# Where in a state step TensorE gathers a state's products, in a selective-scan kernel with three scans a state

**Profile.** How to read it: one execution, slowest core, us unless ns; L and a number is a source line. 1 busy time by engine, 2 the same in 40 slices (tenths; PEclk the granted TensorE clock), 3 DMA queues, 4 the chain that set the end, 5 groups by cost and what they waited for, 6 DMA issues and landing times. The chain is left out here.

```text
span 699.7 us, 10500 instructions; the slowest of 8 cores (697.0 to 699.7 us)
## 1 busy us (share of the span) xinstructions
PE 615.4 (88%) x3651; PEld 498.5 (71%) x3651; DVE 518.0 (74%) x842; ACT 395.9 (57%) x801; POOL 407.5 (58%) x286
## 2 busy tenths in 40 slices
PE   9997789679878978896776769789999999999997
PEld 6674566457556755664555646679999999999997
DVE  6698999999999999999989995595444334343344
ACT  2767666876787679668766664545134124133143
POOL 3299899879897988998799883486000000000000
PEclk9999899999999999999866689989999999999999
DMA  8364533223434544344566710400000000000000
GB/s 185 59 136 94 121 106 110 92 83 103 102 93 81 105 98 106 79 110 95 153 137 144 131 37 1 101 1 2 1 14 1 14 14 1 14 14 1 14 10 18
DMA packets 38692, 48.64 MB, mean 70 GB/s; under 512 B 7152, under 2 KB 37872, under 8 KB 38384
## 3 DMA queue, kind: packets, MB, share of 16 engines
q1 hardware_dynamic: 35520, 44.36, 28.6%
q10 hardware_dynamic: 3120, 3.62, 1.8%
HBM read 45.90 MB, written 2.06 MB: 69 GB/s over the span
## 5 line engine op out<-in xcount | busy, mean ns | idle before, releaser
L921 POOL TENSOR_TENSOR drive<-du,brow 128x1152 f32<-128x1152 f32 x95 | 251.8, 2651 | 9.3 <-DVE du L1039 9.3
L1028 DVE TENSOR_TENSOR_SCAN hst<-far,drive 128x385 f32<-128x385 f32 x192 | 175.0, 943 | 5.2 <-ACT far L716 4.9
L716 ACT ACTIVATE far<-delta,aneg 128x384 f32<-128x384 f32 x192 | 111.0, 585 | 57.6 <-DVE hst L1028 55.2
L502 PE MATMUL gather<-ident,prod 128*128 128x128 f32 x864 | 123.6, 294 | 9.4 <-ACT gather L716 9.4
L502 PEld LDWEIGHTS gather<-ident,prod 128*128 128x128 f32 x864 | 110.5, 153 | 22.0 <-issue 14.5
L1337 POOL TENSOR_SCALAR trs<-tmv 96x3 f32<-96x3 f32 x16 | 7.5, 467 | 194.3 <-DVE tmv L1702 193.8
L896 POOL TENSOR_TENSOR prod<-hst,crow 128x384 f32<-128x384 f32 x96 | 89.6, 933 | 36.2 <-DVE hst L1028 18.8
L497 PE MATMUL cps<-low,pick_r 128*128 128x384 f32 x96 | 52.1, 542 | 57.1 <-DVE prod L1012 56.8
L1012 DVE TENSOR_TENSOR prod<-hst,cps 128x768 f32<-128x768 f32 x96 | 89.1, 928 | 6.5 <-issue 4.1
L1025 DVE TENSOR_TENSOR_SCAN hst<-gather,carry,drive 128x384 f32<-128x384 f32 x80 | 79.7, 996 | 5.6 <-PE gather L502 5.6
L497 PEld LDWEIGHTS cps<-low,pick_r 128*128 128x128 f32 x96 | 19.1, 199 | 88.7 <-DVE prod L1012 83.3
(11 more groups left out here) (244 smaller groups left out, 1276.7 us busy)
## 6 DMA issues: line engine op xcount, KB each, us to landing
brow<-rows_dram SPq DMA_DIRECT2D x96, 192.0 KB, 3.9
crow<-crows_dram SPq DMA_DIRECT2D x96, 192.0 KB, 4.4
out_dram<-x_a SPq DMA_DIRECT2D x8, 144.0 KB, 1.8
weights<-wmm_dram ACTq DMA_DIRECT2D x1, 1024.0 KB, 7.7
weights<-wkt_dram ACTq DMA_DIRECT2D x1, 1024.0 KB, 9.5
x_a<-x_dram SPq DMA_DIRECT2D x1, 936.0 KB, 8.0
out_dram<-x_b SPq DMA_DIRECT2D x8, 72.0 KB, 2.0
weights<-wmt_dram ACTq DMA_DIRECT2D x1, 512.0 KB, 6.9
```

The source lines that it names most:

```text
L502: return nc.tensor.matmul(gather_flat[:, bass.ts(b, P)], src[:, b % ND, bass.ts(b // ND, P)], ident[:], is_transpose=True, start=(s == 0 a ...
L716: nc.scalar.activation(decay[m], delta[:, par, m, :], ACT.Exp, scale=aneg[:, m, s:s + 1]).then_inc(decayed.sem, 1)
L921: nc.gpsimd.tensor_tensor(drive[:, t % RING, :, 1:], du[:], brow[:, t % RING, :].unsqueeze(1).broadcast_to([P, ND, TC]), ALU.mult).then_in ...
L1028: nc.vector.tensor_tensor_scan(hst[:, s % RING, m, :], far[:, m // 2, 0:1 + TC], drive[:, s % RING, m, :], 0.0, ALU.mult, ALU.add).then_in ...
```

**Starting point.**

| what | before |
| --- | --- |
| time, median of 3 runs | 701.84 us (701.66 to 702.05) |
| the profiled execution's own time | 701.54 us |
| its span on the slowest core (core 5) | 699.7 us |
| spans of the eight cores | 697.0 to 699.7 us |
| granted TensorE clock, cores | 0.946 to 0.951 |
| PE busy | 615.4 us (88%) |
| DVE busy | 518.0 us (74%) |
| ACT busy | 395.9 us (57%) |
| POOL busy | 407.5 us (58%) |
| DVE scans of blocks 0 and 2, L1028, 192 | 175.0 us, idle before them 5.2 us |
| DVE scans of block 1, L1025, 80 | 79.7 us, idle before them 5.6 us, by PE gather L502 |
| DVE product with C, L1012, 96 | 89.1 us, idle before it 6.5 us |
| PE gather transposes, L502, 864 | 123.6 us, idle before them 9.4 us, by ACT gather L716 |

**Reference program.**

```python
def _selective_scan(u, delta, A, Bp, Cp, D_param):
    deltaA = jnp.exp(delta[..., None] * A)
    deltaBu = (delta * u)[..., None] * Bp[:, :, None, :]
    ...
    def step(h, abc):
        a_t, b_t, c_t = abc
        h = a_t * h + b_t
        y = jnp.einsum('bds,bs->bd', h, c_t)
        return (h, y)
    ...
    return jnp.moveaxis(ys, 0, 1) + u * D_param
...
xz = jnp.einsum('bhwc,oc->bhwo', x_hwc, in_proj_w)
...                       # depthwise 3x3 convolution, silu, x_proj, dt_proj, softplus
y = _selective_scan(x_flat, delta, A, Bp, Cp, D_param)
...                       # layernorm over channels, times silu(z), out_proj, fuse, instance norm
```

**Change tried.** On TensorE, in the loop over the state steps, the calls of `gather_up` move from behind `spread_c` to the end of the step, behind all of the step's pieces of other work. In the last stage, where no scans are left (`n.off == NS`), the two calls stay where they were. No other engine's program changes.

```diff
@@ def emit(n, par) of TensorE
                         spread_c(n, s, par)
                     if A and s == 6:
                         x_proj(n)
-                    if O and s < 2:
+                    if n.off == NS and s < 2:
                         gather_up(n.shift(-1), ST - 2 + s, (n, s))
-                    if S and s == 8:
-                        gather_up(n, "ud", (n, s))
-                    if S and s >= 2:
-                        gather_up(n, s - 2, (n, s))
                     if n.off == NS and s == 2:
                         pe.wait_ge(zpre_set.sem, zpre_set.after(n.shift(-1), "1"))
                         warm_up(10, win_a)
@@
                         out(n, s - 14)
                     if n.off == NS and s == 14:
                         out_of_last(n)
+                    if O and n.off < NS and s < 2:
+                        gather_up(n.shift(-1), ST - 2 + s, (n, s))
+                    if S and s == 8:
+                        gather_up(n, "ud", (n, s))
+                    if S and s >= 2:
+                        gather_up(n, s - 2, (n, s))
```

**Outcome.** The edit cost 13.8% of the run time.

The changed kernel takes 799.02 us (median of 4 runs, 797.18 to 800.49) against 701.75 us before: ratio 1.138, 95% interval 1.136 to 1.141. It is 97 us slower, and it was forecast at 770 us. Some executions show half of the cores at a lower granted clock and take longer; the times and ratios here are medians of the others.

What follows compares the result with a forecast made beforehand. The prediction took VectorE to bound the kernel in its six chunks of sixteen state steps, with TensorE nearly as full where it convolves. Terms of 22, 14, 22 and 10 us made 68 us, so 770 us, between 742 and 792.

Steps and rivals of the forecast that it cites:

- Eighteen steps with a convolution piece of four taps: TensorE's convolution piece ahead of the late transposes delays the scan of block 1: 1.2 us a step, 22 us.
- Steps 13 to 15: Pieces of the other convolution and output product, two or three steps a chunk: 1 to 1.9 us each, some 14 us.
- Steps 9 to 11: TensorE's filling work waits for ScalarE; transposes and scan behind it come 1 to 2.5 us later: 22 us in all.
- Shorter pieces: TensorE's shorter pieces of other work (z, x, dt) ahead of the late transposes: an estimated 10 us.
- The other side: Early C broadcast and filled gaps remove VectorE's few waits for TensorE, scan's wait hidden: about 693 us; chance of faster 0.04.

**Why the forecast had the cause right and the size too small.**

The main cause is the one forecast. Of the nine transposes of a gathered state, the one of the ninth block is issued first, and each scan of block 1 waits for it, because it writes the PSUM bank from which the scan reads its decay. Behind the step's other TensorE work it comes too late: VectorE's wait for it grew from 5.6 to 115.4 us, and with this ninth transpose alone put back the kernel took 710.8 us, 88 of the 97 us less. The Trainium skill, "PSUM — Partial Sum Buffer", section "PSUM bank collisions raise a hardware error", says that two engines must not be in one bank and the same partitions at once, whatever the columns. The order kept by the two waits fits that; no run here lets them overlap, so none shows what would happen.

The forecast said that the kernel would end at 770 us, between 742 and 792. It took 799.0. Its sum of 68 us had four terms. They can be compared one by one in a run in which TensorE repeated eight transposes in its gap before the broadcast of C. That cost nothing where the clock was up anyway, and it kept the granted clock up in all but 16 of 200 steps:

- Eighteen steps with a convolution piece of four taps (0 to 3) at 1.2 us each, 22 us. Measured 28.9 us (9.2 in steps 0, 19.7 in steps 1 to 3). A plain step, from one broadcast of C to the next, cost 1.42 us, 5.25 against 3.83; the transposes start 2.67 us behind the start of the piece, where 2.37 was taken. With the late gather in steps 1 to 3 alone the kernel took 722.3 us, 20.5 more than before the change. Step 0 was mis-sized: in three chunks it went from 3.82 to 6.85 us. The piece there waits until ScalarE has copied the bank of the output product, and ScalarE does that behind the decay of block 1. With the copy put ahead of that decay it was 5.23.
- Steps 13 to 15, 14 us. Measured 15.3.
- Steps 9 to 11, where TensorE's pieces wait for ScalarE, 22 us. Measured 21.8, with an estimated 2 us at most of low clock in it. The agreement is in part luck: the 5 us a chunk from which the forecast came to 22 would be 25 us over five chunks and 30 over six. It saw the wait but not that it closes a ring: scan, decay of block 1, copy, piece, transposes, scan. With the copies of steps 0, 9, 10 and 11 moved ahead of the decay the kernel took 763.4 us instead of 799.0.
- Shorter pieces, 10 us. Measured 8.8.

Together 74.8 us against 68. The step that failed most is one that the sum left out: the granted clock. The forecast took every duration of TensorE as it was before the change. But the new mutual waits leave TensorE idle for 1.15 us before most broadcasts and for up to 1 us before the pieces, and in steps 7 to 11 of the first five chunks the granted clock was then below 0.9 in 134 of 200 steps, counted over eight cores (granted 0.60 to 0.77 in four of the five steps of one chunk, 5.9 to 7.3 us each). Before the change that had been so in 37 of 200 at little cost: a step of 4.10 us at 0.58 was followed by one of 2.84, together as long as two at the upper clock. Now step 9 took 6.8 us at the low clock instead of 5.4, and all of it lay on the path, since the scan waits for the end of the piece. With 0.9 us of repeated transposes in the gap 16 of the 200 steps were low and the kernel took 778.8 us instead of 799.0. So at least 20 us of the 97 are the clock; with them the forecast of 770 would have been near 790. Why the clock falls in these steps and not in steps 1 to 3, which have the same 1.15 us of idle time before the broadcast, no run shows. The Trainium skill, "TensorE: Matmul & The Clock Gate", section "What's actually happening", says that the low clock is the default state and that activity releases it. The run with repeated transposes agrees, 20.2 us faster with more work.

The other side, 693 us by filled gaps, did not come. The gaps were filled (before the product with C 6.5 to 0.0 us, before the transposes 9.4 to 3.5 us), but that is 12 us against some 110 us of new waiting.

**What to carry to other kernels.**

Before work is moved behind other work on an in-order engine, look for the one instruction in the moved group that another engine waits for, and follow it for a whole step: what is paid is everything that now stands ahead of it, with the waits of those pieces too. Here one transpose of nine carried 88 of 97 us. If such a piece waits for a copy that stands, in a third engine's program, behind something that depends on the same scan, the wait is a ring and comes round in every step; here moving ScalarE's copies ahead of that something opened it and was worth 36 us, the clock's share included. When a change makes TensorE wait, price its pieces at both levels of the clock.

**What the runs showed of the hardware.**

- More TensorE work made the kernel faster. 0.9 us of repeated transposes in gaps of 1.15 us, in up to nine steps of a chunk, brought the steps 7 to 11 with a granted clock below 0.9 from 134 to 16 of 200 and took 20.2 us off 799.0.
- A low clock can cost nothing. Before the change it was below 0.9 in 37 of these 200 steps, and in the chunk shown a step of 4.10 us at 0.58 was followed by one of 2.84 us, as long together as two at the upper clock.
- The clock falls differently by core and by chunk in one program: in one execution step 7 of the chunk shown took 4.19 us on six cores and 5.73 to 5.84 on two, and the spans of eight equal cores ranged from 787.2 to 798.7 us; before the change from 697.0 to 699.7.
- With eight of the nine transposes at their old place and the ninth alone at the end of the step, the kernel took 916.8 us in its one run, 118 us more than with all nine at the end, with a granted clock of 0.847 to 0.869 over the span.
